# A layer of state-space mixer and experts on eight cores: an order of its own for each engine, a scan in pairs, fewer products

**Profiler page.** How to read it: one execution, slowest core, us unless ns; L and a number is a source line. 1 busy time by engine, 2 the same in 40 slices (tenths; PEclk the granted TensorE clock), 3 DMA queues, 4 the chain that set the end, 5 groups by cost and what they waited for, 6 DMA issues and landing times.

```text
span 372.5 us, 6608 instructions; the slowest of 8 cores (365.7 to 372.5 us)
## 1 busy us (share of the span) xinstructions
PE 321.5 (86%) x2565; PEld 209.0 (56%) x2565; DVE 272.6 (73%) x527; ACT 200.2 (54%) x363; POOL 124.6 (33%) x99
## 2 busy tenths in 40 slices
PE   0647959858499996999999799998999999997996
PEld 0517624424165653643444356886878877576985
DVE  2287389889788959979999945769899635983343
ACT  1292191383947793768785644445665567861000
POOL 1155304133532143084335233432445220445200
PEclk9966998998789999899999989998999999998999
DMA  7991520000000000001000055107110010000001
GB/s 191 327 332 71 166 75 0 0 1 2 0 3 0 2 2 1 2 1 57 2 0 0 0 139 202 31 3 255 30 30 15 19 29 0 2 0 0 2 0 56
DMA packets 7934, 19.05 MB, mean 51 GB/s; under 512 B 992, under 2 KB 5600, under 8 KB 7008
## 3 DMA queue, kind: packets, MB, share of 16 engines
q1 hardware_dynamic: 7904, 18.65, 15.8%
HBM read 17.59 MB, written 1.05 MB: 50 GB/s over the span
## 4 chain that ended last, share of the span: by engine, by line
PE 51%; DVE 21%; ACT 4%; issue 4%; POOL 2%; DVEq 0%; ACTq 0%; POOLq 0%
PE bank L958 7%; DVE arena L1501 6%; PE bank L570 6%; PE bank L572 6%; PE bank L571 6%; PE bank L826 5%; PE bank L820 4%; DVE xbc L1713 3%; PE bank L671 3%; PE bank L774 2%; PE bank L782 2%; PE bank L792 2%; DVE late L1501 2%; PE bank L783 2%; DVE hist L1514 1%
## 5 line engine op out<-in xcount | busy, mean ns | idle before, releaser
L1501 DVE SCALAR_TENSOR_TENSOR arena<-arena,parm 128x512 f32<-128x512 f32 x87 | 67.0, 816 | 3.1 <-ACT arena L1018 2.5
L1148 ACT ACTIVATE arena<-bank,da 128x128 f32<-128x128 f32 x128 | 36.5, 371 | 31.9 <-PE bank L783 25.1
L1016 ACT ACTIVATE arena<-bank,ev_bias,ev_scale 128x512 f32<-128x512 f32 x29 | 22.4, 780 | 31.7 <-PE bank L572 18.0
L1704 DVE SCALAR_TENSOR_TENSOR xbc<-xbc,parm,bank 128x128 f32<-128x128 f32 x64 | 19.3, 344 | 20.4 <-PE bank L826 20.1
L958 PE MATMUL bank<-gu_l,xbc 128*128 128x256 f32 x128 | 31.1, 405 | 0.0
L1261 POOL TENSOR_TENSOR arena<-arena 128x512 f16<-128x512 f32 (+1 forms) x9 | 15.3, 1696 | 39.7 <-ACT arena L1080 39.7
L1737 DVE SCALAR_TENSOR_TENSOR wd_l<-bank,gv,wd_l 128x256 f32<-128x256 f32 x32 | 13.9, 479 | 19.9 <-PE bank L958 17.8
L958 PEld LDWEIGHTS bank<-gu_l,xbc 128*128 128x128 f32 x128 | 25.8, 204 | 4.0
L570 PE MATMUL bank<-xh,gu_h 128*128 128x512 f16 (+1 forms) x68 | 26.4, 389 | 1.6 <-DVE arena L1601 1.2
L571 PE MATMUL bank<-xl,gu_h 128*128 128x512 f16 (+1 forms) x68 | 26.4, 388 | 0.0
L572 PE MATMUL bank<-xh,gu_l 128*128 128x512 f16 (+1 forms) x68 | 26.4, 388 | 0.0
(11 more groups left out here) (253 smaller groups left out, 824.3 us busy)
## 6 DMA issues: line engine op xcount, KB each, us to landing
xbc<-w_x SPq DMA_DIRECT2D x4, 640.0 KB, 10.6
xbc<-w_down SPq DMA_DIRECT2D x1, 2176.0 KB, 10.5
arena<-c_rows SPq DMA_DIRECT2D x32, 64.0 KB, 2.1
gu_h<-w_z SPq DMA_DIRECT2D x1, 2048.0 KB, 9.1
gu_l<-w_out SPq DMA_DIRECT2D x1, 2048.0 KB, 8.9
xbc<-w_gu SPq DMA_DIRECT2D x1, 1152.0 KB, 22.1
arena<-x SPq DMA_DIRECT2D x2, 512.0 KB, 9.0
xbc<-w_gu SPq DMA_DIRECT2D x1, 1024.0 KB, 15.1
```

The lines of the kernel that those rows point to most:

```text
L1016: ins = fn(u[n % RU][:, TAPS - 1:UW], b[:, :], ACT.Identity, bias=ev_bias[:, j:j + 1], scale=ev_scale[:, j:j + 1])
L1148: ins = fn(lb[s % 2][:, span(h)], b[:, span(h)], ACT.Exp, bias=da_own[:, q, 4 * g + h:4 * g + h + 1])
L1501: ins = v.scalar_tensor_tensor(a, uu[:, j:j + TT], w, a, ALU.mult, ALU.add)
L1704: ins = v.scalar_tensor_tensor(xx, xx, d_par[:, 2 * g + k:2 * g + k + 1], b[:, span(k)], ALU.mult, ALU.add)
```

**Old kernel.**

- median of 3 runs: 372.41 us (372.26 to 374.31)
- the profiled execution, its own time: 374.32 us
- its span, slowest core (core 1): 372.5 us
- spans of the 8 cores: 365.7 to 372.5 us
- granted TensorE clock, 8 cores: 0.939 to 0.952
- TensorE busy: 321.5 us, 86%
- VectorE busy: 272.6 us, 73%
- ScalarE busy: 200.2 us, 54%
- GpSimd busy: 124.6 us, 33%
- DMA: 19.05 MB, mean 51 GB/s

**Computes.**

```python
x = L0_attn_hidden_states                      # (4, 1024, 256)
xn = _layernorm(x, axis=-1)
x = x + mixer(xn, ...) + experts(xn, ...)

# mixer: H, P, G, S = 32, 64, 8, 32, width 2048
zxbcdt = (hidden_states @ W_in + b_in) * mup_vector
xBC = silu(causal_conv(xBC, 4 taps) + conv_b)   # 2560 channels
dt = jax.nn.softplus(dt + dt_bias)
a = jnp.exp(dt * -jnp.exp(A_log))
db = dt[..., None, None] * x[..., None] * Bh[:, :, :, None, :]
states = lax.associative_scan(combine, (a, db), axis=1)[1]
y = jnp.einsum('blhps,blhs->blhp', states, Ch) + D_param[None, None, :, None] * x
y = y.reshape(Bb, Ll, D_SSM) * jax.nn.silu(z)
yg = y.reshape(Bb, Ll, G, D_SSM // G)
var = jnp.mean(yg * yg, axis=-1, keepdims=True)
y = (yg * lax.rsqrt(var + EPS)).reshape(Bb, Ll, D_SSM) * norm_w
return y @ W_out + b_out

# experts: one shared (inner width 704), 8 routed (176 each), top 2
sh = _silu_and_mul(x @ Ws_gate_up, I_SH) @ Ws_down
gu = jnp.einsum('th,ehi->eti', x, We_gate_up)
eo = jnp.einsum('eti,eih->eth', _silu_and_mul(gu, I_MOE), We_down)
return sh * sigmoid(x @ W_sgate.T) + jnp.einsum('eth,te->th', eo, combine)
```

**Change tried.**

- The list of the middle stage is broken into single operations (a convolution, its silu, a turn, the states, the up products, the down products, the high and the low half of the hidden values), so that each engine's own order follows from where its operation stands. The list is rewritten.
- The states of the preceding chunk are computed a group at a time, with the four heads innermost instead of the quarters.
- The weights of the routed experts are spread over a block of columns with one product, from a matrix of choices that is loaded, instead of up to four. The decay rows of a group likewise: one product instead of four.
- The scan goes in pairs of groups: both carried parts, then both parts within the quarter. Four buffers instead of two for the decays and their products. The other work of the scan stands at other steps.
- The sums of squares use a matrix of ones as the stationary side and the squares as 512 moving columns, four groups into four row blocks of a bank; VectorE copies the bank and TensorE turns it. The squares of odd blocks move to GpSimd, and its additions of pairs are dropped.
- Two small constants more are loaded.

```diff
@@ middle stage
-    ("feed", 0), ("prev", 0), ("tokens", 1), ("gram", WGU), ("norms", WGU), ("small", 0),
...
+    ("conv", 0), ("feed", 0), ("tokens low", 1), ("tokens", 1), ("gram", WGU), ("norms", WGU), ("spread", WGU),
...
+    ("weigh b", 0), ("hidden low", 3), ("conv", 4), ("hidden high", 3), ("turn", 1), ("silu", 3), ("experts", 5),
+    ("split", (WDOWN, 1)), ("inner", 5), ("turn", 2), ("split", (WDOWN, 2)), ("states", 1), ("conv", 5), ("down", 0),
...
@@ states of the preceding chunk
-                for e in range(2):
-                    h = first + e
-                    for q in range(Q):
+                for q in range(Q):
+                    for h in range(4):
+                        e = q * P + h % 2 * HP
                         last = mm(prev_state[S * h:S * (h + 1), g * HP:(g + 1) * HP], prev_bp[q][:, g, h, :],
-                                  x_tok[j % 2][:, q * P + e * HP:q * P + (e + 1) * HP], start=q == 0, stop=q == Q - 1,
+                                  x_tok[(j + h // 2) % 2][:, e:e + HP], start=q == 0, stop=q == Q - 1,
                                   skip_group_check=True)
@@ expert weights
-                    last = weights_onto(slice(0, P), sel[E + 1][:, parts[0]:parts[0] + 1].broadcast_to([3 * (E + 1), P]))
-                    for j, part in enumerate(parts):
...
-                        last = weights_onto(slice(32 * j, 32 * j + 32), pick)
-                last.then_inc(d_full.sem, 1)
+                    chosen = sel[E + 1][:, first:first + 1].broadcast_to([KB, P])
+                mm(b[0:m, :], chosen, cmbb[:, :], start=True, stop=True).then_inc(d_full.sem, 1)
@@ decay rows
-                    for h in range(4):
-                        e = mm(eo[S * h:S * (h + 1), span(r)], sel[H][:, 4 * g + h:4 * g + h + 1].broadcast_to([96, S]),
-                               cumb[:, span(q)], start=True, stop=True, skip_group_check=True)
+                    e = mm(eo[:, span(r)], head_of[:, g, :], cumb[:, span(q)], start=True, stop=True)
@@ scan
-                mix(s)
-                if s == 0:
+                if s % 2 == 0:
+                    continue
+                carried(s - 1)
+                carried(s)
+                within(s - 1)
+                within(s)
+                if s == 1:
@@ sums of squares
+            def square_sums(k):
...
+                for e in range(2):
...
+                    for g in range(GH * k, GH * (k + 1)):
...
+                        r = S * (g % GH)
+                        last = mm(acc_bank[k][r:r + S, :], one[:, 0:1].broadcast_to([P, S]), sz[2 * g + e], start=e == 0,
+                                  stop=e == 1, skip_group_check=True)
+                last.then_inc(s_rows, 1)
+
+            def turn_sums(k):
+
+                pe.wait_ge(s_taken, k + 1)
                 for q in range(Q):
-                    k = q * GH + g % GH
-                    for part in squares:
-                        last = mm(acc_bank[g // GH][:, k:k + 1], part[:, span(q)], one[:, 0:1], start=part is squares[0],
-                                  stop=part is squares[-1], skip_group_check=True)
-                last.then_inc(s_gs.sem, 1)
+                    last = nc.tensor.transpose(acc_bank[k][:, span(q)], sum_rows[k][:, span(q)], ident)
+                last.then_inc(s_gs, 1)
```

More of the change, by code:

```diff
@@ L46 @@
 PARTS = [E] * (I_SH // 32) + [e for e in range(E) for _ in range(I_MOE // 32)] + [E + 1 + i for i in range(E * TAIL // 32)]
+MIXED = [n for n in range(NF) if PARTS[4 * n] <= E and len(set(PARTS[4 * n:4 * n + 4])) > 1]
 EPS = 1e-5
@@ L114 @@
-    ("experts", 14), ("own", 9), ("experts", 15), ("own", 10), ("experts", 16),
+    ("conv", 0), ("feed", 0), ("tokens low", 1), ("tokens", 1), ("gram", WGU), ("norms", WGU), ("spread", WGU),
+    ("scale", WGU), ("silu", 0), ("high", (WGU, 0)), ("exp", 0), ("small", 0), ("take small", 0), ("largest", WGU),
+    ("low", (WGU, 0)), ("feed", 1), ("route", 0), ("feed", 2), ("experts", 0), ("inner", 0), ("experts", 1),
+    ("hidden high", 0), ("split", (WGU, 1)), ("split low", (WGU, 1)), ("hidden low", 0), ("conv", 1), ("inner", 1),
@@ new lines @@
+    ("gram", WDOWN), ("norms", WDOWN), ("conv", 2), ("split", (WGU, 2)), ("experts", 2), ("silu", 1),
+    ("split low", (WGU, 2)), ("inner", 2), ("spread", WDOWN), ("hidden high", 1), ("turn", 0), ("experts", 3),
+    ("hidden high", 2), ("feed", 3), ("silu", 2), ("scale", WDOWN), ("dt", 0), ("hidden low", 1), ("largest", WDOWN),
+    ("hidden low", 2), ("inner", 3), ("conv", 3), ("inner", 4), ("split", (WDOWN, 0)), ("experts", 4), ("feed", 4),
+    ("tail decay", 0), ("tail", 0), ("split low", (WDOWN, 0)), ("take tail", 0), ("two banks", 0), ("feed", 5),
@@ new lines @@
+    ("hidden high", 5), ("feed", 8), ("silu", 5), ("silu", 6), ("states", 4), ("down", 2), ("conv", 7), ("inner", 7),
+    ("turn", 5), ("experts", 7), ("states", 5), ("down", 3), ("split", (WGU, 3)), ("hidden high", 6), ("silu", 7),
+    ("experts", 8), ("conv", 8), ("inner", 8), ("dt", 1), ("down", 4), ("turn", 6), ("turn", 7), ("states", 6),
+    ("silu", 8), ("hidden high", 7), ("own", 0), ("hidden low", 7), ("split low", (WDOWN, 2)), ("own conv", 0),
+    ("experts", 9), ("own", 1), ("inner", 9), ("state", 0), ("states", 7), ("turn", 8), ("split low", (WDOWN, 3)),
@@ new lines @@
+    ("down", 5), ("states", 8), ("hidden high", 8), ("own silu", 0), ("own conv", 1), ("hidden low", 8),
+    ("own conv", 2), ("hidden high", 9), ("own", 2), ("own silu", 1), ("down", 6), ("down", 7), ("sums", 0),
+    ("take sums", 0), ("own", 3), ("three banks", 0), ("experts", 10), ("inner", 10), ("own conv", 3),
+    ("experts", 11), ("hidden high", 10), ("own silu", 2), ("own", 4), ("hidden low", 9), ("inner", 11),
+    ("own silu", 3), ("own conv", 4), ("own", 5), ("experts", 12), ("inner", 12), ("own conv", 5), ("down", 8),
@@ new lines @@
+    ("own silu", 4), ("hidden high", 11), ("hidden low", 10), ("own", 6), ("hidden high", 12), ("own silu", 5),
+    ("own conv", 6), ("own conv", 7), ("inner", 13), ("own conv", 8), ("hidden low", 11), ("hidden low", 12),
+    ("own", 7), ("down", 9), ("experts", 13), ("own silu", 6), ("own", 8), ("own silu", 7), ("own", 9),
+    ("hidden high", 13), ("experts", 14), ("inner", 14), ("down", 10), ("own conv", 9), ("hidden low", 13),
+    ("own silu", 8), ("hidden low", 14), ("cum", 0), ("down", 11), ("take cum", 0), ("down", 12), ("experts", 15),
@@ L115 @@
+    ("inner", 15), ("own silu", 9), ("hidden high", 14), ("hidden low", 15), ("experts", 16), ("hidden high", 15),
+    ("inner", 16),
 ]
@@ L130, in ring_a @@
             out += ["pc"] * (p == NPREV // 2 - 1) + [("pu", n) for n in pair(p, NPREV)]
-        if what == "prev":
-            out += [("pxt", n) for n in pair(p - LAG, NPREV) if n >= NB]
+        if what == "turn":
+            out += [("pxt", n) for n in pair(p, NPREV) if n >= NB]
         if what == "own":
@@ L158, in ring_d @@
     for what, p in MAIN:
-        out += {"small": ["small"], "gram": [("gram", p)], "spread": [("spread", p)], "tail": ["ptail"]}.get(what, [])
+        out += {"small": ["small"], "gram": [("gram", p)], "spread": [("spread", p)], "tail": ["ptail"],
+                "sums": ["sums"], "cum": ["cum"]}.get(what, [])
         if what == "two banks":
@@ L179, in ring_d @@
         if q + 1 < Q:
-            out += {2: [("st", q), ("xt", q + 1, 0)], 4: [("xt", q + 1, 1)], 6: [("xt", q + 1, 2)],
-                    7: [("xt", q + 1, 3)]}.get(g, [])
+            if g == STATES_AT:
+                out.append(("st", q))
+            out += [("xt", q + 1, r) for r in X_AT.get(g, [])]
         if q + 2 < Q and g == 5:
@@ L197, in banks_in_turn, with layer_program @@
     return bank_of, before
-def layer_program(nc, x, w_x, w_z, w_small, w_gu, w_out, w_down, par, rows, constf, constb, c_rows, out):
+def layer_program(nc, x, w_x, w_z, w_small, w_gu, w_out, w_down, par, rows, constf, constb, picks, heads, c_rows, out):
     ctx = ExitStack()
@@ L345, in layer_program @@
         at[0] = G * 4 * HP
-        cm = carve(G * P).rearrange("p (g i) -> p g i", g=G)
+        cm_flat = carve(G * P)
+        cm = cm_flat.rearrange("p (g i) -> p g i", g=G)
+        sum_rows = [cm_flat[:, k * TT:(k + 1) * TT] for k in range(2)]
         eb = carve(G * P).rearrange("p (g i) -> p g i", g=G)
@@ L349, in layer_program @@
         at[0] = top
-        lb = [carve(4 * P) for _ in range(2)]
-        mb = [carve(4 * P) for _ in range(2)]
+        more = xs[0:4]
+        lb = [carve(4 * P) for _ in range(2)] + more[0:2]
+        mb = [carve(4 * P) for _ in range(2)] + more[2:4]
         at[0] = high
@@ L479, in layer_program @@
         s_odd = Signal(sem("s_odd"), list(range(GH)))
-        s_pair = Signal(sem("s_pair"), list(range(G - 1)))
-        s_gs = Signal(sem("s_gs"), list(range(G)))
+        s_rows = sem("s_rows")
+        s_taken = sem("s_taken")
+        s_gs = sem("s_gs")
         s_gv = Signal(sem("s_gv"), [0, 1])
@@ L526, in _ @@
```

(131 more changed lines are left out.)

146 lines of the change are left out of this document (61 added, 85 removed).

**Forecast.** TensorE was taken to bound the kernel nearly everywhere. All 7 us in scan and end, 7 of 9 in the middle stage and 2 from the finer order make 16: 372.4 becomes about 356 us, range 346 to 367.

**Outcome.** Faster: a run takes 3.9% less time than it did.

The changed kernel takes 358.68 us (357.61 to 359.24, 4 runs) beside 373.34 us for the kernel before (372.26 to 374.31, 4 runs). The ratio is 0.9605, with a 95% interval of 0.9561 to 0.9648: 14.7 us less. In some executions, whichever the kernel, the cores of one die show a lower granted clock and take some per cent longer; only the others are compared in this document, and where both dies can't be used it goes by cores 0 to 3.

What follows compares the result with a forecast made beforehand.

Steps and rivals of the forecast that it cites:

- The states, 6.4 us of work: Preceding chunk's states: new head order gives 32 products the scan's rate, 0.52 us for 1.32, 8 times 0.8 us off TensorE.
- The expert weights, 3 us: Broadcast of the expert weights: 31 products fall to 17 at a mean of 0.29 us, about 3 us off TensorE.
- the decay rows, 1 us: Decay rows: four full products replace 16 small ones of 0.34 us, eight times, saving 0.1 us each, 1 us.
- Seven of nine us of the middle stage on the path: Middle stage: 9 us leave TensorE, which waits already; with VectorE's work unchanged, perhaps 7 of them are gained.
- The finer order, 2 us: Middle stage: the finer order of operations recovers another 2 us of about 23 lost to order and waits.
- The end, 4 us of sums and 2 us of waits: End: sums of squares fall from 7.7 to 3.5 us, saving 4; without GpSimd's pair additions about 2 idle us go.
- The strongest way to the other side: Scan: pairing holds two of three result banks, gaps of 1 us a pair, 16 us; about 378 us; slower, chance 0.09.

**Why the time came out as predicted, and why the terms did not.**

The total was forecast as 16 us less, 356 us; it was 14.7 us less, 358.7. The terms under it were less good than the sum, and that they nearly cancelled was luck: the middle stage was to give 9 us and gave 5.3, the scan was to give 1 and gave 3.6, the end was to give 6 and gave 6.5.

**What made the kernel faster.** The main cause is that TensorE gets through the same computation in less time, in all three stages: its busy time on the slowest core fell from 321.5 to 297.3 us. The cheaper products of the middle stage and scan, put into the old kernel alone, brought the mean span of the cores from 369.0 to 364.5 us. The new way to sum the squares, alone, brought the kernel to 366.1 us beside 372.1 to 374.2. The pairing of the scan, taken out again, cost 2.6 us there. Together: 3.7 to 4.0 us from the middle products, 6.4 from the end, 2.6 from the pairing, about 1 from the decay rows; the rewritten order of the middle adds 1.3. The sum is 15.0 to 15.3 us, and the mean span fell by 15.4.

**The states, 6.4 us of work.** The forecast was 0.8 us less for each of eight groups of 32 products, as their neighbours now write different quarters of the array. Right in kind: the order of the same 256 products alone takes a group from 1.32 to 0.66 us in the chain. The busy time of all fell by more, from 13.0 to 5.2 us, because two of the eight groups took 2.28 and 2.36 us in the kernel before, at a granted clock of 0.55 and 0.50. The Trainium skill, in TensorEngine Tiling (Array Packing), section "When to Use Tiling", lists a stationary side of 32 columns as a case for four column tiles. The traces agree in direction, with a factor of 2 here, between two orders of products that all have 32 columns.

**The expert weights, 3 us, and the decay rows, 1 us.** The weights fell from 8.9 us to 7.0 (4.1 and 2.9), 1.9 us. The forecast priced each at 0.29 us, the busy time of 31 products of mixed shapes divided by their number; the 16 that write all 128 rows took 6.2 us even before, 0.39 each, and such ones are what is left: 17 in 7.0 us. The decay rows of four groups fell from 0.34 to 0.22 us in the chain, eight times, and gave about 1 us of the scan (1.2 with the cheaper products in the old kernel).

**Seven of nine us of the middle stage on the path.** This is the step that failed, in size. TensorE's removed work was forecast to count at 7 of 9; it counted at 3.7 of 9.1 us in the old order and 4.0 of 10.0 in the new one. The prediction had the two busy times, 159.65 and 153.25 us in 183.00, and named VectorE "close behind", but then priced the stage as TensorE's. With one of the four taps of the preceding chunk's convolution left out, 10.4 to 13.3 us of VectorE's work, the stage became 5.3 us shorter: neither engine sets it alone, and work taken off either is worth 0.4 to 0.5 of its time.

**The finer order, 2 us.** It gave 1.3. What it gained in overlap it paid for partly in VectorE's time: busy 160 us in place of 153, where the prediction took VectorE's work as unchanged. The largest part of the rise is in the taps of the convolutions, 114 operations in both kernels: 67.0 + 20.0 us before, 72.9 + 21.9 after. Their median is 0.74 us in both; the longest took 2.74 us before and takes 5.07 now.

```profile
L1501 DVE SCALAR_TENSOR_TENSOR arena<-arena,parm 128x512 f32<-128x512 f32 x87 | 67.0, 816 | 3.1 <-ACT arena L1018 2.5 <-ACT late L1018 0.6
L1501 DVE SCALAR_TENSOR_TENSOR late<-late,parm 128x512 f32<-128x512 f32 x27 | 20.0, 741 | 0.0
...
L1521 DVE SCALAR_TENSOR_TENSOR arena<-arena,parm 128x512 f32<-128x512 f32 x87 | 72.9, 885 | 1.3 <-ACT arena L1047 1.3
L1521 DVE SCALAR_TENSOR_TENSOR late<-late,parm 128x512 f32<-128x512 f32 x27 | 21.9, 810 | 0.0
```

This timeline of the changed kernel (VectorE) shows two places.

```profile
60.88 3.12 DVE L1534 COPY hist<-arena 128x3 f32<-128x3 f32 x2
63.91 5.59 DVE L1519 TENSOR_SCALAR arena<-arena,parm 128x512 f32<-128x512 f32 x2
69.42 4.95 DVE L1521 SCALAR_TENSOR_TENSOR arena<-arena,parm 128x512 f32<-128x512 f32 x6
...
127.64 9.28 DVE L1521 SCALAR_TENSOR_TENSOR arena<-arena,parm 128x512 f32<-128x512 f32 x6
```

Of the last line, six taps took 9.28 us, where the six at 69.42 took 4.95. The copies of the first line take 0.23 us for two at 126.59, and the same two TENSOR_SCALARs 1.00 us. GpSimd, in the same time:

```profile
59.81 4.09 POOL L1254 TENSOR_TENSOR gu_l<-wd_h,gu_h 128x2048 f16<-128x2048 f32 x1 [19.05 <-ACT gu_h L1018]
63.85 1.17 POOL L1290 TENSOR_TENSOR arena<-arena 128x512 f16<-128x512 f32 x1
64.97 4.24 POOL L1254 TENSOR_TENSOR gu_l<-wd_l,gu_h 128x2048 f16<-128x2048 f32 x1
...
127.33 4.83 POOL L1254 TENSOR_TENSOR gu_l<-xbc,gu_h 128x2304 f16<-128x2304 f32 x1 [7.09 <-ACT gu_h L1018]
```

The copies end at 64.00, when GpSimd's first long operation is over (63.90). The first TENSOR_SCALAR meets the short one and takes 1.39 us; the second starts behind the start of the second long one and takes 4.28, until 69.50, when that is over (69.21). These operations of VectorE ended only when the GpSimd operation that they met had ended. The Trainium skill, in SBUF — State Buffer, section "Who interferes with whom", says that the two share a pair of ports, and that when an operation of VectorE in a mode with two ports meets one of GpSimd, the one issued first holds the pair and the other blocks fully; the trace agrees, with 5.59 us in place of 1.00. Not every such meeting is new: the 14 copies of this form took 10.6 us in the kernel before and 5.2 in the changed one. And TensorE, which needs VectorE's next result, stood idle for 10.9 us and started again at half pace, at a granted clock of 0.50, the lower of the two levels (1.2 GHz where the other is 2.4):

```profile
63.84 0.38 PE L605 MATMUL bank<-xh,gu_l 128*128 128x512 f16 x1
75.09 0.61 PE L603 MATMUL bank<-xh,gu_h 128*128 128x512 f16 x1 [10.88 <-DVE arena L1621]
75.49 0.63 PE L604 MATMUL bank<-xl,gu_h 128*128 128x512 f16 x1
75.92 0.63 PE L605 MATMUL bank<-xh,gu_l 128*128 128x512 f16 x1
```

From start to start these take 0.40 to 0.43 us and, from 80.3 us on, 0.22. This is read from the trace; what another place for those GpSimd operations would give was not tried, so their part in the middle stage's shortfall is not measured.

**The end, 4 us of sums and 2 us of waits.** The 6 us were right (6.4 with the new end alone), the split was not. The sums went from 7.7 us to 2.49 + 2.08 and 0.88 for the eight turns, about 5.4 in all: 2.3 us saved, not 4, as the new form was estimated at 3.5. Idle time fell by 2.3 us, from 5.7 to 3.4 (mean of the 8 cores), about as forecast; in the kernel before, the sums of the groups 4 to 7 asked of TensorE one group of output products later, with nothing else changed, gave 1.3 to 1.9 us. The rest was not forecast: the 128 output products, the same before and after, took 30.2 us before (mean of the 8 cores) and 28.4 after, as the granted clock of the end rose from 0.96 to 0.99. That comes with the new end and is not the chance of one execution. On cores 0 to 3, these products take 28.2 us on every core in each of the five kernels traced with the new end, and 28.8 to 31.5 on every core in each of the three with the old one. What in the old end brings the granted clock down is open: with the long wait for GpSimd taken out it still fell, to 0.65 in a window of 4 us.

**The strongest way to the other side.** It was that pairing two groups holds two of three result banks and opens gaps of 1 us a pair, 16 us. The waits came, but small: idle time in the scan is 5.2 us with the pairing and 2.6 in the changed kernel with it taken out. The pairing was not in the sum as a gain, and it is one, 2.6 us: with two changes fewer between products on 128 columns and products on 64, a pair takes 2.06 us in place of 2.40.

**What to carry to other kernels.**

In a stage where two engines were each busy over 80% of the time, a microsecond taken from one was worth 0.4 to 0.5; price it so, or take work from both. Put small products that write different quarters of the array next to each other, and group products of one column form: the order of the same instructions took 32 products from 1.32 to 0.66 us in one place and 5.2 us off TensorE's busy time in another. Price a product by its own shape, and not by the mean of a group of mixed shapes. When operations are moved, look at which operations of GpSimd they now meet.

**What the hardware showed that was not expected.**

- Changing between 128-column and 64-column products costs TensorE time. A pair of groups took 2.40 us with four such stretches and 2.06 with two; the scan's busy time was 85.20 and 79.98 us with the same instructions at a granted clock of 1.00. The Trainium skill, in TensorEngine Tiling (Array Packing), section "Key Properties", says that changing the tiling mode drains the engine; the runs agree that a change costs, with about 0.17 us for each one saved.
- A copy of three columns on VectorE took 3.05 us beside a long GpSimd operation; two of them take 0.23 us otherwise.
- The granted clock can be low while TensorE never pauses: 0.65 in a window of 4.00 us with 4.00 us busy, behind one of 4.00 us busy at 1.00.
- The form of the sums of squares goes with the speed of the products between them: 128 output products took 28.2 us on each of cores 0 to 3 with the new form and 28.8 to 31.5 with the old one.
